# Splitting the opening of a two-layer network kernel by batch halves, and running layer 0's attention slots one batch after the other

## The chip, the cores and the metric

The kernel runs on one core of one Trainium2 chip. Its time is the device time of one execution in microseconds. The engines are TensorE (PE, with its weight loads as PEld), VectorE (DVE), ScalarE (ACT), GpSimd (POOL) and SyncE (SP), which here only issues transfers. Each runs its own list of instructions in order, and they meet through semaphores.

## The reference

The input x is 2 batches of 1024 tokens with 128 features. Layer 0 normalises x and feeds the result xn to two branches that are added to x. One is a test-time-training MLP: a scan over the tokens takes a gradient step per token on (W1, b1, W2, b2), and the trained MLP is applied to x W_Q. The other is a block of causal attention with 16 heads of 8 features and a mixture of four experts. Its head part is what the change touches:

```python
h = _rms(x, n1_w)
heads = lambda w_: (h @ w_.T).reshape(B, T, HEADS, HD).transpose(0, 2, 1, 3)
q = _rms(heads(wq), qn_w)          # each head of 8 features by its own root mean square, times a weight
k = _rms(heads(wk), kn_w)
v = heads(wv)
scores = jnp.einsum('bhqd,bhkd->bhqk', q, k) * HD ** (-0.5)
...
attn = jax.nn.softmax(scores, axis=-1)
```

Layer 1 normalises again and adds an attention of 16 heads of 64 features and a mixture of eight experts.

## The kernel before

Tokens lie on the 128 partitions, 16 tiles of 128 tokens (8 a batch). The **front** loads x in two halves and the weights W0 in one transfer, makes constants on POOL, normalises (`norm`, lines 1239 to 1254 on DVE and 1020 to 1026 on ScalarE), turns XN into XT on TensorE, sums squares per token (`rms`, line 1260), makes q, k, v of all heads (line 1904), evicts them with a scale per token into `QKV` (line 1038), squares (1044), sums per head (1281), takes roots (1049) and reciprocals (1287, 1297), and multiplies by the inverse and the weights. Attention is computed on a rounded high part and a low remainder: `HI` (line 1059) and `LO` (line 1294). For batch 0 the three products are on DVE (1289 to 1291); for batch 1 they, its high and its low part are on POOL, behind the keys, queries and tokens of slot 0 (lines 907 to 917).

Then come eight **slots** of attention, each with 4 heads of one batch; slot s has batch s % 2 and heads group s // 2. A slot's order is written out by hand (`SLOT_HEAD`, `SLOT`, `SLOT_TAIL`), merging three streams: the training steps of two chunks of tokens ("t"), the first half of the slot's own attention ("f": transposes of keys `tk`, of queries `tq`, and 48 score pieces `a` whose row maxima DVE takes at lines 1493 and 1496), and the second half of the slot before ("s": scores again, exponentials on ScalarE, the weighted sums and their turning back). POOL stages keys and queries of the next slot (`keys`, `queries`, lines 869 to 881), tokens of the next chunk, and masks diagonal blocks (line 891). `kta` and `tmqs` have two buffers, one per parity of the slot. TensorE may run two score pieces ahead of DVE's maxima. In the training steps the lines to know are 1380 to 1383 (`zb`, `vb`), 1395 (`sl`, after ScalarE's tanh), 1448 (`grc`, the difference) and 1413 (`dd`); 1480 casts turned keys into `kta`, and 1094 is ScalarE's cast of turned queries into `qta` and `qtb`, stacks that POOL clears once (line 834).

After slot 7 follow the rest of layer 0 and layer 1, which the change leaves as they are.

Every engine's first wait is for all constants together:

```python
pool.memset(tmqs[:, :, :, :], 0.0).then_inc(const_ready, 1)   # last of the constants
...
dve.wait_ge(const_ready, N_CONST)
...
dve.wait_ge(x_loaded, 32)                                     # both halves of x
```

Of the kernel before, what the change touches and what calls it, by code (L numbers as in the profile page):

```python
# [7 lines left out]
F32 = mybir.dt.float32  # L8
F32R = mybir.dt.float32r
# [6 lines left out]
P = 128  # L16
# [17 lines left out]
HG = 4  # L34
# [29 lines left out]
W0_AT, W0_N = offsets(W0_PARTS)  # L64
W1_AT, W1_N = offsets(W1_PARTS)
# [16 lines left out]
def program(nc, x_in, w0_in, w1_in, out):  # L82
    with ExitStack() as ctx:
# [28 lines left out]
        HI = pe_[:, :, :, :].rearrange("p h m n -> p (h m n)").rearrange("p (t n) -> p t n", t=NT)  # L112
# [6 lines left out]
        hss, hsd = ots[:, 0, :], ots[:, 1, :]  # L119
        wqkv_n = sb("wqkv_n", [P, 3 * D])  # L120
# [123 lines left out]
        x_loaded, w0_loaded, w1_loaded = sem("x_loaded"), sem("w0_loaded"), sem("w1_loaded")  # L244
        const_ready = sem("const_ready")
# [58 lines left out]
        LAST = [3, NB - 1]  # L304
        TRIPS = B * H0 // HG
# [369 lines left out]
        def head_rows(h):  # L675
# [17 lines left out]
        a0_zero, wo_zero = sem("a0_stacks_cleared"), sem("wo_rows_cleared")  # L693
# [13 lines left out]
        def of_batch(b):  # L707

            return slice(b * TB, (b + 1) * TB)

        def head_half(v, b):

            return v[:, b * TB * 32:(b + 1) * TB * 32]

        def head_factors(b):

            def heads_of(lo, hi):
                return QKV[:, of_batch(b), lo:hi].rearrange("p t (h e) -> p t h e", e=HD0)
# [17 lines left out]
        def _(sp):  # L736
            xs = x_in.rearrange("(t p) d -> p t d", p=P)
            sp.dma_start(X[:, 0:TB, :], xs[:, 0:TB, :]).then_inc(x_loaded, 16)
            sp.dma_start(X[:, TB:NT, :], xs[:, TB:NT, :]).then_inc(x_loaded, 16)
            sp.dma_start(W0[:, :], w0_in).then_inc(w0_loaded, 16)  # L740
# [55 lines left out]
        def _(pool):  # L796
# [8 lines left out]
            pool.sem_inc(t_pool.sem, t_pool.per_trip)  # L805
            link(pool.memset(ident[:, :], 0.0))
            for e in range(E1):
                pool.memset(by_place[:, e:e + 1], float(E1 - e)).then_inc(pool_chain, 1)
                count[0] += 1
            link(pool.affine_select(out=ident[:, :], in_=ident[:, :], compare_op=ALU.not_equal, fill=1.0, base=0,  # L810
                                    pattern=[[-1, P]], channel_multiplier=1))
# [11 lines left out]
            link(pool.memset(zero[:, :], 0.0))  # L823
            link(pool.memset(eps[:, 0:1], LN_EPS))
            link(pool.memset(eps[:, 1:2], RMS_EPS))
# [49 lines left out]
            def queries(b, g):  # L875
                tmq = tmqs[:, b, :, :]
# [17 lines left out]
            def slot(s, before, b, g, more):  # L894


                values(before, b, g)
                tokens(1, before)
                diagonals(before, DIAG0[0:4])
                if more:  # L900
                    keys(s + 1, b, g + 1)
                    wait(pool, f0_pe, ("tq2", 1), before)
                    queries(b, g + 1)
                tokens(0, s)
                diagonals(before, DIAG0[4:8])

            keys(0, 0, 0)
            queries(0, 0)
# [10 lines left out]
            keys(1, 1, 0)  # L919
            queries(1, 0)  # L920
            for i in range(TRIPS // 2 - 1):
                slot(i * 2 + 1, i * 2, 0, i, True)
                slot(i * 2 + 2, i * 2 + 1, 1, i, True)
            slot(TRIPS - 1, TRIPS - 2, 0, TRIPS // 2 - 1, False)
# [1485 lines left out]
```

## Time and profile before

| what | value |
|---|---|
| time, median of 3 runs | 1410.28 us (1407.78 to 1412.69) |
| span of the profiled execution, first to last instruction | 1407.5 us |
| TensorE busy | 1292.0 us (92%) |
| DVE busy | 1080.3 us (77%) |
| ScalarE busy | 759.0 us (54%) |
| POOL busy | 344.1 us (24%) |

The profiled execution is known by its span alone, which leaves out what lies before the first and after the last instruction; it is 2.8 us under the median of the runs. Busy times are shares of the whole span and mix the stages: the front (up to about 48 us), slot 0 (to about 108 us), slots 1 to 7 (to about 565 us) and the rest have different limits. So the stage is read first, and in it which wait ends last.

### The profile page before, as it was taken

How to read it: one execution, taken by the hardware profiler on the slowest of the kernel's cores; microseconds unless marked ns; L12 is line 12 of the kernel's file. 1: busy time of each engine (PE TensorE's matmuls, PEld its weight loads, DVE VectorE, ACT ScalarE, POOL GpSimd, SP SyncE). 2: the span in 40 equal slices, each digit the busy share in tenths (PEclk: the TensorE clock that was granted, in tenths of full speed). 3: DMA queues.
4: the chain of work that ended last, by engine and by line, in shares of the span. 5: the costliest groups of instructions: out<-in, count | busy, mean ns of one | idle time of the engine just before them, and what ended most of it. 6: DMA issues, size and time to landing. Idle time of an engine off the chain costs nothing. (4 is left out here: it accounts for less than half of the span.)

```text
span 1407.5 us, 26515 instructions
## 1 busy us (share of the span) xinstructions
PE 1292.0 (92%) x8834; PEld 987.0 (70%) x8834; DVE 1080.3 (77%) x3367; ACT 759.0 (54%) x1647; POOL 344.1 (24%) x464
## 2 busy tenths in 40 slices
PE   4389999999999999979985898999999999999997
PEld 2367777777777777656554676678788888888776
DVE  4988888989898989463237876788777887787776
ACT  3316465555555555634332565666666666666664
POOL 4501011111111010100005166433221233333264
PEclk9589999999999999999997999999999999999999
DMA  2000000000000000010000320202221012220012
GB/s 103 1 1 1 1 1 1 1 1 2 1 1 1 1 1 1 1 46 0 0 0 0 90 68 30 70 1 61 61 61 41 28 54 61 61 61 9 9 33 59
DMA packets 39554, 36.21 MB, mean 26 GB/s; under 512 B 2304, under 2 KB 38144, under 8 KB 39168
## 3 DMA queue, kind: packets, MB, share of 16 engines
q1 hardware_dynamic: 37376, 30.36, 7.2%
q0 software_dynamic: 2048, 4.20, 1.0%
q8 instruction: 71, 1.16, 0.3%
q14 instruction: 59, 0.48, 0.1%
HBM read 26.17 MB, written 8.39 MB: 25 GB/s over the span
## 5 line engine op out<-in xcount | busy, mean ns | idle before, releaser
L1103 ACT ACTIVATE pe_<-PS 128x512 f32<-128x512 f32 (+3 forms) x384 | 176.0, 488 | 138.8 <-PE PS L2113 134.4
L1819 DVE CUSTOM_DVE_ANT_0 PS<-PS,mask_row 128x128 f32<-128x128 f32 (+7 forms) x256 | 193.8, 765 | 48.3 <-PE PS L2264 46.2
L1171 ACT ACTIVATE PN<-PS,NM 128x128 f32<-128x128 f32 (+7 forms) x256 | 189.2, 740 | 74.4 <-DVE NM L1819 42.8
L2271 PE MATMUL PS<-ident,PN 128*128 128x128 f32 x1152 | 176.5, 276 | 11.6 <-DVE pe_ L1827 7.4
L2263 PE MATMUL PS<-KA,QA 128*128 128x512 f32 (+3 forms) x384 | 157.5, 411 | 16.7 <-ACT PN L1171 6.4
L2271 PEld LDWEIGHTS PS<-ident,PN 128*128 128x128 f32 x1152 | 135.8, 141 | 49.5 <-issue 30.5
L2093 PE MATMUL PS<-kta,qta 128*128 128x512 f32 (+3 forms) x384 | 149.4, 416 | 10.7 <-DVE tmqs L1493 6.8
L2113 PE MATMUL PS<-qtb,kta 128*128 128x512 f32 (+3 forms) x384 | 133.0, 385 | 0.9 <-ACT pe_ L1103 0.9
L891 POOL TENSOR_SCALAR_AFFINE_SELECT pe_<-pe_ 128x512 f32<-128x512 f32 x64 | 41.1, 642 | 362.5 <-ACT pe_ L1103 362.5
L2264 PE MATMUL PS<-KB,QA 128*128 128x512 f32 (+3 forms) x384 | 129.1, 349 | 0.0
L1493 DVE CUSTOM_DVE_ANT_0 PS<-PS,W 128x128 f32<-128x128 f32 (+3 forms) x256 | 124.7, 494 | 2.8 <-PE PS L2093 1.5
L984 POOL CAST KA<-RAW 64x512 fp32r<-64x512 f32 x64 | 39.3, 613 | 356.9 <-DVE RAW L1841 330.4
L2093 PEld LDWEIGHTS PS<-kta,qta 128*128 128x128 f32 x384 | 74.0, 196 | 51.8 <-DVE NMH L1496 15.5
L1179 ACT ACTIVATE pe_<-PS 128x512 f32<-128x512 f32 (+3 forms) x136 | 68.0, 515 | 71.1 <-PE PS L2271 70.4
L1179 ACT ACTIVATE PTB<-PS 128x512 f32<-128x512 f32 (+3 forms) x136 | 68.0, 514 | 66.5 <-PE PS L2271 65.8
L2263 PEld LDWEIGHTS PS<-KA,QA 128*128 128x128 f32 x384 | 73.9, 192 | 32.7 <-issue 18.5
L990 POOL TENSOR_TENSOR KB<-RAW,KA 64x512 fp32r<-64x512 f32 x64 | 92.3, 1442 | 4.3
L1496 DVE TENSOR_REDUCE NMH<-PS 128x1 f32<-128x512 f32 x128 | 87.7, 685 | 3.1 <-PE PS L2093 2.7
L2113 PEld LDWEIGHTS PS<-qtb,kta 128*128 128x128 f32 x384 | 69.3, 190 | 25.0 <-issue 12.0
L2130 PE MATMUL PS<-pe_,arena 128*32 128x512 f32 (+3 forms) x768 | 81.8, 498 | 0.0
L2264 PEld LDWEIGHTS PS<-KB,QA 128*128 128x128 f32 x384 | 74.1, 193 | 9.8 <-issue 4.1
L1855 DVE TENSOR_TENSOR QA<-RAW,QA 64x512 fp32r<-64x512 f32 x64 | 62.6, 979 | 15.4 <-POOL QA L978 14.1
(309 smaller groups left out, 2917.3 us busy)
## 6 DMA issues: line engine op xcount, KB each, us to landing
W<-w SPq DMA_DIRECT2D x40, 384.0 KB, 4.2
W<-by_expert SPq DMA_DIRECT2D x10, 256.0 KB, 5.0
expert_out<-YS SPq DMA_DIRECT2D x10, 256.0 KB, 2.3
W<-w SPq DMA_DIRECT2D x1, 2508.0 KB, 10.9
by_expert<-WOZ SPq DMA_DIRECT2D x2, 1024.0 KB, 6.9
W<-w SPq DMA_DIRECT2D x1, 1536.0 KB, 6.0
X<-x SPq DMA_DIRECT2D x2, 512.0 KB, 4.9
out<-X SPq DMA_DIRECT2D x2, 512.0 KB, 3.2
```

The lines of the kernel that those rows point to most:

```text
L990: ins = pool.tensor_tensor(KB[rows, b, h, cols], RAW[rows, 1, cols], KA[rows, b, h, cols].bitcast(F32), ALU.subtract)
L1103: act.activation(pe_[:, h, n % 2, 0:w], PS[:, 4 + h % 2, 0:w], ACT.Exp, scale=HD0 ** -0.5)\
L1171: act.activation(prob_rows(u, r), scores_of(u), ACT.Exp, bias=NM[:, u:u + 1], scale=-1.0, accum_out=SM[:, r % 2, u:u + 1]).then_inc(score_ ...
L1179: act.activation(dst, src, ACT.Copy).then_inc(turned_a, 1)
L1493: dve.tensor_tensor_reduce(piece, piece, mask_row0[:, 512 - w:512], -1.0, -MASKED, ALU.add, ALU.min, dst).then_inc(f0_dve.sem, 1)
L1496: dve.tensor_reduce(dst, piece, AX.X, ALU.max, negate=True).then_inc(f0_dve.sem, 1)
L1819: dve.tensor_tensor_reduce(scores_of(u), scores_of(u), mask_row[:, S - w:S], -HD1 ** -0.5, -MASKED, ALU.add, ALU.min, NM[:, u:u + 1]).then ...
L2093: ins = pe.matmul(PS[:, bank, 0:w], qta[:, h, i * P:(i + 1) * P], kta[:, b, 512 * k:512 * k + w], start=True, stop=True)
L2113: ins = pe.matmul(PS[:, 4 + h % 2, 0:w], kta[:, 1 - b, j * P:(j + 1) * P], qtb[:, h, q0:q0 + w], start=True, stop=True)
L2263: pe.matmul(piece, query, KA[:, b, h, lo:lo + n], start=True, stop=False)
L2264: ins = pe.matmul(piece, query, KB[:, b, h, lo:lo + n], start=False, stop=True)
L2271: ins = pe.transpose(PS[:, ring_bank[item, r], (j - 4 * k) * P:(j - 4 * k + 1) * P], prob_rows(u, r)[:, j * P:(j + 1) * P], ident[:, :])
```

## The change

Constants and loads get a semaphore each (`eps_ready`, `zero_ready`, `ident_ready`, one per half of x), and W0 is loaded in two parts, the mixture's weights second. ScalarE takes a first Sqrt of a constant and clears `qta`; POOL clears `qtb` later with a memset. Normalisation is done per batch; the sum of squares per token is taken as variance times inverse deviation squared. The head norms go in quarters of four tiles, ordered by hand on DVE and ScalarE, with the high part written in place of `LO`. The slots run batch 0 first (slots 0 to 3), then batch 1 (slots 4 to 7). Batch 1's products leave POOL: on DVE ahead of score piece 8, slot 1 makes its two inverse products, slot 2 its four weight products, slot 3 its two low parts; ScalarE makes the two high copies at the start of slot 3. POOL waits for batch 1's low parts (`hlo` at 4) before it stages the keys of slots 4 and on.

```diff
+W0_FIRST = W0_AT["e0_up"][0]
...
-        HI = pe_[:, :, :, :].rearrange("p h m n -> p (h m n)").rearrange("p (t n) -> p t n", t=NT)
+        inv1 = sb("inv1", [P, TB * 32])
...
+        LATE_HIGH, LATE_AT = 3, 8
...
+        def of_half(b, k):
+            return slice(b * TB + 4 * k, b * TB + 4 * k + 4)
+        def inverse_of(b, k):
+            return inv1[:, 4 * k * 32:(4 * k + 4) * 32] if b else head_quarter(hss, b, k)
+        def batch0(s):
+            return s // (TRIPS // B)
+        def group0(s):
+            return s % (TRIPS // B)
...
-            sp.dma_start(W0[:, :], w0_in).then_inc(w0_loaded, 16)
+            for b in range(B):
+                sp.dma_start(X[:, b * TB:(b + 1) * TB, :], xs[:, b * TB:(b + 1) * TB, :]).then_inc(x_loaded[b], 16)
+            sp.dma_start(W0[:, 0:W0_FIRST], w0_in[:, 0:W0_FIRST]).then_inc(w0_loaded, 16)
+            sp.dma_start(W0[:, W0_FIRST:], w0_in[:, W0_FIRST:]).then_inc(mix_loaded, 16)
...
+            link(pool.memset(eps[:, 0:1], LN_EPS))
+            pool.memset(eps[:, 1:2], RMS_EPS).then_inc(eps_ready, 1)
+            pool.memset(zero[:, :], 0.0).then_inc(zero_ready, 1)
...
-            for stack in (qta, qtb):
-                ins = pool.tensor_copy(stack[:, :, :], zero[:, :].unsqueeze(2).broadcast_to([P, HG, S]))
-            ins.then_inc(a0_zero, 1)
...
-            pool.wait_ge(xt_done[0], NC)
+            pool.wait_ge(xt_done[0], 3)
...
+            pool.memset(qtb[:, :, :].bitcast(F32), 0.0).then_inc(b0_zero, 1)
+            pool.wait_ge(xt_done[0], NC)
             pool.wait_ge(first_kv, 1)
-            pool.wait_ge(hlo, 1)
+            pool.wait_ge(hlo, 2)
...
+                if s + 1 < TRIPS:
+                    if batch0(s + 1):
+                        pool.wait_ge(hlo, 4)
+                    keys(s + 1, batch0(s + 1), group0(s + 1))
                     wait(pool, f0_pe, ("tq2", 1), before)
+                    queries(s + 1, batch0(s + 1), group0(s + 1))
...
-            pool.wait_ge(hinv, 1)
-            by_head, by_qn, by_kn = head_factors(1)
-            link(pool.tensor_tensor(by_head[0], by_head[0], by_head[1], ALU.mult))
-            link(pool.tensor_tensor(by_qn[0], by_qn[0], by_qn[1], ALU.mult))
-            link(pool.tensor_tensor(by_kn[0], by_kn[0], by_kn[1], ALU.mult))
-            raw, high = QKV[:, of_batch(1), 0:2 * D], HI[:, of_batch(1), :]
-            link(pool.tensor_copy(high.bitcast(F32R), raw))
-            pool.tensor_tensor(LO[:, of_batch(1), :], raw, high, ALU.subtract).then_inc(hlo, 1)
-            pool.wait_ge(hlo, 2)
...
-            act.wait_ge(const_ready, N_CONST)
...
+            act.wait_ge(eps_ready, 1)
+            act.activation(rms_sd[:, 0:1], eps[:, 0:1], ACT.Sqrt).then_inc(act_chain, 1)
+            act.wait_ge(zero_ready, 1)
+            act.copy(qta[:, :, :], zero[:, :].unsqueeze(2).broadcast_to([P, HG, S])).then_inc(a0_zero, 1)
+            for b in range(B):
+                act.wait_ge(ln_var[0], TB * (b + 1))
+                act.activation(sd[:, b * TB:(b + 1) * TB], mv[:, b * TB:(b + 1) * TB, 1], ACT.Sqrt, bias=eps[:, 0:1])\
+                    .then_inc(ln_sd[0], 1)
...
+            def high(b, k):
+                act.wait_ge(hnorm, 2 * b + k + 1)
+                act.copy(LO[:, of_half(b, k), :].bitcast(F32R), QKV[:, of_half(b, k), 0:2 * D]).then_inc(hhi, 1)
+            turned_tokens(0)
+            act.wait_ge(rms_ss[0], 1)
+            act.activation(rms_sd[:, :], ssq[:, :], ACT.Sqrt, bias=eps[:, 1:2]).then_inc(rms_sq[0], 1)
+            turned_tokens(1)
+            turned_tokens(2)
+            turned_tokens(3)
+            act.wait_ge(rms_ready, 1)
+            evict(range(0, 4))
+            square(0, 0)
+            evict(range(4, 8))
+            square(0, 1)
+            root(0, 0)
+            evict(range(8, 10))
+            root(0, 1)
+            evict(range(10, 12))
+            square(1, 0)
+            high(0, 0)
+            evict(range(12, 14))
+            high(0, 1)
+            evict(range(14, 16))
+            square(1, 1)
+            root(1, 0)
+            root(1, 1)
...
             act.wait_ge(a0_zero, 1)
+            act.wait_ge(b0_zero, 1)
...
+            for s in range(1, TRIPS):
+                if s == LATE_HIGH:
+                    high(1, 0)
+                    high(1, 1)
+                slot(SLOT, s, s - 1)
...
-            dve.wait_ge(const_ready, N_CONST)
...
+            for b in range(B):
+                dve.wait_ge(x_loaded[b], 16)
+                for t in range(b * TB, (b + 1) * TB):
+                    ins = dve.bn_stats(stats[:, t, :], X[:, t, :])
+                link(ins)
+                for t in range(b * TB, (b + 1) * TB):
+                    dve.bn_aggr(mv[:, t, :], stats[:, t, :]).then_inc(ln_var[0], 1)
+            for b in range(B):
+                dve.wait_ge(ln_sd[0], b + 1)
+                link(dve.reciprocal(rstd[:, b * TB:(b + 1) * TB], sd[:, b * TB:(b + 1) * TB]))
+                for t in range(b * TB, (b + 1) * TB):
+                    dve.tensor_scalar(XN[:, t, :], X[:, t, :], mv[:, t, 0:1], rstd[:, t:t + 1], ALU.subtract,
+                                      ALU.mult).then_inc(ln_done[0], 1)
+            link(dve.tensor_tensor(ssq[:, :], mv[:, :, 1], rstd[:, :], ALU.mult))
+            dve.tensor_tensor(ssq[:, :], ssq[:, :], rstd[:, :], ALU.mult).then_inc(rms_ss[0], 1)
             dve.wait_ge(w0_loaded, 16)
             dve.tensor_scalar(wqkv_n[:, :], w0("wqkv"), w0("n1"), None, ALU.mult).then_inc(qkv_w, 1)
-            rms(0)
...
+            def by_inverse(b, k):
+                by_head = head_factors(b, k)[0]
+                link(dve.tensor_tensor(by_head[0], by_head[0], by_head[1], ALU.mult))
+            def by_weights(b, k):
+                _, by_qn, by_kn = head_factors(b, k)
+                dve.tensor_tensor(by_qn[0], by_qn[0], by_qn[1], ALU.mult).then_inc(hscale, 1)
+                dve.tensor_tensor(by_kn[0], by_kn[0], by_kn[1], ALU.mult).then_inc(hscale, 1)
+                dve.wait_ge(hscale, 4 * b + 2 * k + 2)
+                dve.sem_inc(hnorm, 1)
+            def low(b, k):
+                dve.wait_ge(hhi, 2 * b + k + 1)
+                dve.tensor_tensor(LO[:, of_half(b, k), :], QKV[:, of_half(b, k), 0:2 * D], LO[:, of_half(b, k), :],
+                                  ALU.subtract).then_inc(hlo, 1)
+            head_sums(0, 0)
+            head_inverse(0, 0)
+            by_inverse(0, 0)
+            head_sums(0, 1)
+            by_weights(0, 0)
+            head_inverse(0, 1)
+            by_inverse(0, 1)
+            by_weights(0, 1)
+            low(0, 0)
+            head_sums(1, 0)
+            low(0, 1)
+            head_sums(1, 1)
+            head_inverse(1, 0)
+            head_inverse(1, 1)
+            dve.wait_ge(const_ready, N_CONST)
...
                 for r in order:
+                    if r == ("a", LATE_AT):
+                        for k in range(2):
+                            if s == 1:
+                                by_inverse(1, k)
+                            elif s == 2:
+                                by_weights(1, k)
+                            elif s == LATE_HIGH:
+                                low(1, k)
...
-            pe.wait_ge(const_ready, N_CONST)
+            pe.wait_ge(ident_ready, 1)
...
+            pe.wait_ge(const_ready, N_CONST)
             pe.wait_ge(first_xc, 1)
...
-            pe.wait_ge(hlo, 1)
+            pe.wait_ge(hlo, 2)
...
+            pe.wait_ge(mix_loaded, 16)
             with pe.Fori(0, NC) as c:
```

## Rows read from the trace of the kernel before

**Rows 1.** The page: the span, and the granted clock in 40 slices

```profile
span 1407.5 us, 26515 instructions
...
PEclk9589999999999999999997999999999999999999
```

**Rows 2.** Slots 1 and 7: us, busy PE, PEld, DVE, ACT, POOL, granted clock, DMA

```profile
107.60:172.90 65.30, 64.01 (x459) 47.57 (x458) 58.09 (x216) 36.76 (x78) 8.73 (x20) 1.00 0.00 1
...
499.50:564.70 65.20, 63.77 (x464) 47.91 (x462) 58.15 (x218) 35.91 (x76) 6.51 (x13) 1.00 0.01 1
```

**Rows 3.** Timeline of DVE, front: start, duration, line, operation, idle before it

```profile
10.09 3.19 DVE L1244 BATCH_NORM_STATS2 stats<-X 128x6 f32<-128x128 f32 x16 [10.09 <-POOL tmqs L831]
...
16.49 4.70 DVE L1252 TENSOR_SCALAR XN<-X,mv,rstd 128x128 f32<-128x128 f32 x16
...
21.56 0.28 DVE L1260 CUSTOM_DVE_ANT_0 arena<-XN 128x128 f32<-128x128 f32 x1
...
34.85 1.75 DVE L1287 RECIPROCAL ots<-ots 128x256 f32<-128x256 f32 x1 [0.57 <-ACT ots L1049]
...
38.97 1.22 DVE L1290 TENSOR_TENSOR arena<-arena,W 128x1024 f32<-128x1024 f32 x1
...
43.56 2.28 DVE L1294 TENSOR_TENSOR arena<-arena,pe_ 128x2048 f32<-128x2048 f32 x1
...
48.94 0.69 DVE L1480 CAST kta<-PS 128x512 fp32r<-128x512 f32 x1
```

**Rows 4.** Timeline of ScalarE, front, slot 0, and the start of slot 3

```profile
14.56 1.28 ACT L1022 ACT_TABLE_LOAD   x1 [14.56 <-DVE mv L1247]
...
21.76 0.59 ACT L1026 COPY XT<-PS 128x512 f32<-128x512 f32 x1 [0.44 <-PE PS L1893]
25.16 0.31 ACT L1030 ACTIVATE rms_sd<-ssq,eps 128x16 f32<-128x16 f32 x1 [2.81 <-DVE ssq L1260]
25.79 4.16 ACT L1038 ACTIVATE arena<-PS,rms_r 128x384 f32<-128x384 f32 x8 [0.32 <-DVE rms_r L1268]
...
41.48 1.90 ACT L1059 CAST pe_<-arena 128x2048 fp32r<-128x2048 f32 x1 [2.84 <-DVE arena L1291]
...
50.84 2.38 ACT L1094 CAST qta<-PS 32x512 fp32r<-32x512 f32 x4 [0.30 <-PE PS L2078]
...
239.08 1.27 ACT L1103 ACTIVATE pe_<-PS 128x512 f32<-128x512 f32 x2 [1.68 <-PE PS L2113]
```

**Rows 5.** Timeline of SP's queue, and the instructions on X: landing

```profile
0.82 0.45 SPq L738 DMA_DIRECT2D X<-x  x1
1.33 0.57 SPq L739 DMA_DIRECT2D X<-x  x1
...
DMA to landing us min/median/max: 4.3/4.9/5.5
```

**Rows 6.** Timeline of DVE, slot 0, and line 1382 once more in slot 1

```profile
50.00 2.29 DVE L1382 TENSOR_SCALAR vb<-kvs,st 128x128 f32<-128x128 f32 x1
...
59.56 4.46 DVE L1413 SCALAR_TENSOR_TENSOR dd<-th,du 128x128 f32<-128x128 f32 x1
63.94 0.68 DVE L1480 CAST kta<-PS 128x512 fp32r<-128x512 f32 x1
...
109.14 0.28 DVE L1382 TENSOR_SCALAR vb<-kvs,st 128x128 f32<-128x128 f32 x1
```

**Rows 7.** Timeline of POOL: one stack's clear; first and last of five products

```profile
13.67 3.60 POOL L834 CAST qtb<-zero 128x4096 fp32r<-128x4096 f32 x1
...
48.46 3.75 POOL L912 TENSOR_TENSOR arena<-arena,ots 128x2048 f32<-128x2048 f32 x1
...
59.37 4.50 POOL L917 TENSOR_TENSOR arena<-arena,pe_ 128x2048 f32<-128x2048 f32 x1
```

**Rows 8.** The page's costliest groups: busy, mean ns of one, idle before

```profile
L891 POOL TENSOR_SCALAR_AFFINE_SELECT pe_<-pe_ 128x512 f32<-128x512 f32 x64 | 41.1, 642 | 362.5 <-ACT pe_ L1103 362.5
```

**Rows 9.** Timeline of TensorE: the first transposes of slot 0

```profile
47.20 1.09 PE L2078 MATMUL PS<-ident,arena 128*128 128x128 f32 x4 [1.70 <-POOL arena L873]
```

More of the change, by code:

```diff
@@ L873, in keys, with queries @@
                 pool.tensor_copy(put(tmk, 2 * HD0), heads(QKV, b, g, D)).then_inc(s0_keys, 1)
-            def queries(b, g):
-                tmq = tmqs[:, b, :, :]
+            def queries(trip, b, g):
+                tmq = tmqs[:, trip % 2, :, :]
                 pool.tensor_copy(put(tmq, 0), heads(QKV, b, g, 0))
@@ L1106, in _ @@
             slot(SLOT_HEAD, 0, None)
-            act.wait_ge(hlo, 2)
-            for i in range(TRIPS // 2 - 1):
-                slot(SLOT, i * 2 + 1, i * 2)
-                slot(SLOT, i * 2 + 2, i * 2 + 1)
-            slot(SLOT, TRIPS - 1, TRIPS - 2)
+            for s in range(1, TRIPS):
+                if s == LATE_HIGH:
+                    high(1, 0)
+                    high(1, 1)
+                slot(SLOT, s, s - 1)
             slot(SLOT_TAIL, TRIPS, TRIPS - 1)
@@ L1469, in _, with slot @@
             dve.wait_ge(first_copy, 1)
-            def slot(order, s, before, b, g):
-                kta_, tmq = kta[:, b, :], tmqs[:, b, :, :]
+            def slot(order, s, before):
+                kta_, tmq = kta[:, s % 2, :], tmqs[:, s % 2, :, :]
                 for r in order:
+                    if r == ("a", LATE_AT):
[6 more added lines that the diff above has]
+                                low(1, k)
                     if r[0] == "t":
@@ L1514, in slot @@
                                           .broadcast_to([P, 4, HG, HD0]), ALU.mult).then_inc(s0_dve.sem, 1)
-            slot(SLOT_HEAD, 0, None, 0, None)
-            dve.wait_ge(hlo, 2)
-            for i in range(TRIPS // 2 - 1):
-                slot(SLOT, i * 2 + 1, i * 2, 1, i)
-                slot(SLOT, i * 2 + 2, i * 2 + 1, 0, i)
-            slot(SLOT, TRIPS - 1, TRIPS - 2, 1, TRIPS // 2 - 1)
-            slot(SLOT_TAIL, TRIPS, TRIPS - 1, 0, TRIPS // 2 - 1)
+            slot(SLOT_HEAD, 0, None)
+            for s in range(1, TRIPS):
+                slot(SLOT, s, s - 1)
+            slot(SLOT_TAIL, TRIPS, TRIPS - 1)
             dve.wait_ge(t_dve.sem, t_dve.at((1, "b2c"), TRIPS - 1))
@@ L1899, in _, with heads_in @@
             pe.wait_ge(qkv_w, 1)
-            for t in range(NT):
-                pe.wait_ge(xt_done[0], t // 4 + 1)
-                if t >= 4:
-                    pe.wait_ge(qkv_done, t - 3)
-                pe.matmul(PS[:, 4 + t % 4, 0:3 * D], XT[:, t * P:(t + 1) * P], wqkv_n[:, :], start=True, stop=True)\
-                    .then_inc(qkv_ps, 1)
+            def heads_in(ts):
+                for t in ts:
+                    pe.wait_ge(xt_done[0], t // 4 + 1)
+                    if t >= 4:
+                        pe.wait_ge(qkv_done, t - 3)
+                    pe.matmul(PS[:, 4 + t % 4, 0:3 * D], XT[:, t * P:(t + 1) * P], wqkv_n[:, :], start=True, stop=True)\
+                        .then_inc(qkv_ps, 1)
+            heads_in(range(NT))
             def mm(*args, **kw):
@@ L2057, in turn_bank_freed, with slot @@
                     wait(pe, f0_act, ("qa" if kind == "tq" else "qb", half, HG - 1), s)
-            def slot(order, s, before, b):
+            def slot(order, s, before):
+                b = s % 2
                 for r in order:
@@ L2133, in slot @@
                         ins.then_inc(s0_pe.sem, 1)
-            slot(SLOT_HEAD, 0, None, 0)
-            for i in range(TRIPS // 2 - 1):
-                slot(SLOT, i * 2 + 1, i * 2, 1)
-                slot(SLOT, i * 2 + 2, i * 2 + 1, 0)
-            slot(SLOT, TRIPS - 1, TRIPS - 2, 1)
-            slot(SLOT_TAIL, TRIPS, TRIPS - 1, 0)
+            slot(SLOT_HEAD, 0, None)
+            for s in range(1, TRIPS):
+                slot(SLOT, s, s - 1)
+            slot(SLOT_TAIL, TRIPS, TRIPS - 1)
             pe.wait_ge(s0_dve.sem, s0_dve.at(("zt", 1), TRIPS - 1))
```

123 lines of the change are left out of this document (45 added, 78 removed).

## The prediction

> **What bounds the kernel now.** I read the page first. The span is 1407.5 us, and TensorE's granted clock, at 0.9 or more nearly everywhere else, is 0.5 in the second slice of 35 us and 0.8 in the third, so the opening stretch is where something is odd [rows 1]. Next the busy time of each engine per layer-0 slot: seven stretches of 65.3 us in which TensorE is busy 64 us and DVE 58 us [rows 2]. Both are nearly full, DVE's 7 us of idle being short waits; so any work added to DVE inside a slot is dear, and any moved out of the front is only a gain if the front's own chain shortens. Third the timeline up to the first cast of slot 0 (line 1480, 48.94 us), on DVE [rows 3] and on ScalarE [rows 4]. It is one chain: DVE sits until the last constant (10.09), then statistics, the Sqrt table load, normalisation, 16 sums of squares, 16 evictions, the head norms, and the casts and subtractions, nearly without overlap. Fourth DVE in slot 0, where instructions of 0.28 us elsewhere take 2.29 and 4.46 us [rows 6], exactly while POOL makes batch 1's head products, 48.46 to 63.87 [rows 7]. Those two stretches are what the change touches.
>
> **The front, step by step.** DVE no longer waits for the constants but for its half of x. The loads start at 0.82 and 1.33 and land 4.3 and 5.5 us later [rows 5]: 5.1 and 6.8. Statistics and their aggregation take 4.4 us for 16 tiles (10.09 to ScalarE's release at 14.56) [rows 3, 4], so 2.2 a batch: batch 0 is done at 7.3, batch 1 at 9.5. The table load (1.28) and a clear of `qta` on ScalarE are put ahead of this. The clear has 4096 elements a partition and POOL's row says 3.60; ScalarE's cast of 2048 took 1.90, so 3.8 [rows 4, 7]. Started near 1.2, both end at 6.5, under the loads and statistics; without that cover they cost up to 5.1.
> Then reciprocal (0.25, estimated from the 1.75 of 256 columns, most of it fixed cost), 8 tiles of XN at 4.70/16 = 0.29 each [rows 3], 2.35 in all, and the same for batch 1: 12.1 and 14.7. The 16 sums of squares (21.56 to 25.16, 3.6 us) become two products on 16 columns, about 0.4: 15.1; the root 0.31: 15.4 [rows 3, 4]. The last three copies of XT (0.59 each, [rows 4]) stand behind the root, so the first eviction starts at 17.2 instead of 25.79: 8.6 us sooner.
> From there DVE and ScalarE alternate on quarters. Prices: four evictions 2.1 (4.16/8 each), square or high copy of 1024 elements 0.95 (half of 1.90), sum, inverse product and low each 1.2 (the 128x1024 product is 1.22, the subtraction 2.28/2), two weight products 1.3, reciprocal 0.9 (1.75/2), root 0.3 [rows 3, 4]. Evictions and square end at 20.2, sums 21.4; ScalarE goes on with four evictions and a square and takes the root only at 23.6; reciprocal 24.5, product 25.7, second sums 26.9, its root 27.2, weights 28.2, reciprocal 29.1, product 30.4, weights 31.7, high copy 32.7; DVE then low, sums of batch 1, low: 35.5 releases POOL (it was 45.84, the end of line 1294 [rows 3]). DVE still has sums, two reciprocals, a clear and g1 ahead of its first cast: 1.2 + 0.9 + 0.9 + 1.4 (the clear and g1 are what the old 3.1 us from 45.84 to 48.94 hold beside a reciprocal of 1.75), so 39.9. POOL's keys, from 45.84 to the first transposes at 47.20, and those transposes (1.09, [rows 9]) take 2.5 us together and fit in these 4.4. **Front: 48.94 - 39.9 = 9.0 us gained.** Nearly all comes from ahead of the evictions; the quarters only trade one wait for another (ScalarE's in-order list holds roots behind evictions). Bounds: 6, if x lands a us later or a quarter more is queued wrongly; 11, if the head part also overlaps.
>
> Hidden parts: clearing `qtb` on POOL (3.6, [rows 7]) runs from about 17, while POOL has nothing else until 35.5; the kv copy that waits for it comes near 37. W0 in two loads adds one issue on SP, whose queue is empty until layer 0 ends. The batch-major order moves POOL's and DVE's addresses only: 0. `const_ready` is now waited on at about 35 and was set at 10.
>
> **Slot 0.** From the first cast to the second (line 1480) DVE takes 15.0 us now, 48.94 to 63.94 [rows 3, 6]. Instructions there are stretched by the five POOL instructions: `vb` 2.29 against 0.28 in slot 1, `dd` 4.46 [rows 6]. With POOL's products gone, what is late next is ScalarE's four casts into `qta`, 50.84 to 53.22 [rows 4], which free the bank for the next four transposes (1.09, [rows 9]): the second cast could start at 54.4, 9.5 sooner; TensorE then has not used the stall to get three groups of products ahead, so I take 9.0. **Slot 0: 9.0 gained**, bounds 7 and 10.5 (15.0 less some 4.5, its 13 instructions at 0.28 to 0.68). The rest of slot 0 runs partly at the lower clock, 1.2 GHz [rows 1]; I leave it as it is. A mean of 0.8 over the third slice is some 14 us at that level; as DVE is busy there for most of the time too, I let a fifth of it, 3 us, be lost or won.
> A rule of the Trainium skill bears here (SBUF — State Buffer, Who interferes with whom): a DVE instruction with two SBUF inputs contends with a GpSimd instruction that reads SBUF, and whoever starts first holds the port for the whole instruction. It explains the stretched rows, but it also speaks against the change: the products that return in slots 1 to 3 are such DVE instructions, and POOL reads SBUF there. By it those eight instructions could each wait for one POOL instruction, at most 0.64 each, and the net gain below would be 5 us smaller.
>
> **Slots 1 to 3.** DVE gets, ahead of score 8, two inverse products (2 x 1.22), four weight products of half that size (about 2.6 with their wait) and two subtractions (2.3): 7.4 us [rows 3]. In slot 1 this falls at 123.60 of the old clock, where mask selects of 642 ns run on POOL [rows 8]. Behind it on DVE stand scores 8 and on, and the training step's `g3`; TensorE waits for the score banks two ahead and for `g3`, so the stop reaches it at once. Of DVE's 7 us idle per slot [rows 2], the waits for ScalarE's tanh repeat and can't be won back; only waits for TensorE can, which I put at 0.3 a slot. I take 6.5; bounds 0 and 7.4, nearer the upper since both engines are full. ScalarE gets two high copies (1.9) at the start of slot 3. At a slot's start it is idle 1.7 us (239.08, [rows 4]), so 0.3; bounds 0 and 1.9. POOL waits for batch 1's low parts in slot 3 before it stages slot 4's keys; behind it stand queries, one chunk of tokens and late mask selects, none due for a quarter slot: 0.
>
> **Sum.** 9.0 + 9.0 - 6.5 - 0.3 = 11.2 us off the profiled span of 1407.5: 1396.3. The median of the runs is 1410.28, 2.8 above that span, so 1399.1 as timed.
>
> **Rivals.**
> (a) The inserted products are absorbed: cost 0 to 2 in place of 6.8. For it: 7 us idle per slot. Against: DVE works through one list in order, so an idle moment later in the slot helps only where it was a wait for work that the stop lets finish. Time 1410.3 - 18 + 2 = 1394.
> (b) Full price and port waits: 7.4 + 1.9 + up to 5 for eight instructions held by 0.64 us POOL instructions, 14.3: 1410.3 - 18 + 14.3 = 1406.6; half of the waits gives 1404. For it: a `dd` of 4.46 shows how long a hold can be. Against: POOL is busy only 8.7 of 65.3 us in a slot [rows 2].
> (c) The change does not do what it says in slot 0: not POOL's products but the low clock and the ScalarE to TensorE chain set it, and only 3 come back: 1410.3 - 12 + 6.8 = 1405.1, within what can't be told from no change. Against: the stretched rows begin and end with POOL's.
> (d) Slower: each inserted stop lets TensorE's granted clock fall to 1.2 GHz, as it did within slot 0 (0.5 and 0.8 in its slices, [rows 1]). TensorE is busy 64 of 65.3 us in a slot [rows 2], so a us at half clock loses up to 0.5. The gain is gone at 23 us of such clock in slots 1 to 3, 11.2/0.5; beyond 31 the kernel is measurably slower, and at 40 the time is 1410.3 - 11.2 + 20 = 1419. Against: a stop of 2.5 us in a full slot is small, and every slice of the slots stands at 0.9 or more [rows 1].
>
> **How the numbers follow.** A measurement of this kernel tells about 0.3% (4.2 us) from no change, so faster ends at 1406.1. Forecast (1395 to 1403) 0.58, (a) 0.16, (b) 0.12, (c) 0.08, (d) 0.06. Of (b) 0.03 and of (c) 0.06 lie within 0.3%, of (d) 0.01: same 0.10, slower 0.05, faster 0.85. The range takes the front's and slot 0's bounds, the absorbed products below and (b) above: 1391 to 1407.
>
> **What will show it.** First eviction near 17 (wrong if past 20), first cast of slot 0 near 40, the second cast 5 to 6 us behind the first, instead of 15. Slots 1, 2 and 3 of about 67.6 us each, slots 4 to 7 of 65.3 as before. If slots 1 to 3 stay 65.3, (a); if the clock row of them is below 1, (d); if DVE's new products take more than 1.3 us, (b). The forecast is wrong if ScalarE's list makes the quarters slower than the halves, or if something queued behind POOL's new wait is due sooner than I read.

## The result and the profile after

The median went from 1412.69 to 1406.06 us (five runs of each on one chip), a ratio of 0.9951 [0.993, 0.9973]: 6.6 us, 0.5%, faster. One of the five runs of before took 3181.86 us and does not enter the ratio, which goes by fast runs alone; the median of its other four (the three that gave 1410.28, and 1414.71) is 1411.49, by which the gain is 5.4. I had forecast 11.2. The change's profiled execution has a span of 1404.2, 3.3 below that of [rows 1], and 1405.97 as timed. That before's median stands further above its profiled span (1412.69 against 1407.5) than the change's does (1406.06 against 1404.2) is the other half of the 6.6. In every run on record whose span is known the time is 1.7 to 1.9 us above the span, so before's profiled execution took about 1409.3 (an estimate from this): it was faster than its median, and my 2.8 between span and median held part of that.

The page after, span and granted clock in 40 slices, beside [rows 1]:

```profile
span 1404.2 us, 26518 instructions
...
PEclk9699999999999999989997999999999999999999
```

The second slice rose from 0.5 to 0.6 and the third from 0.8 to 0.9; at this width little else shows: a slice behind the slots, near 650 us, goes from 0.9 to 0.8. DVE's timeline in the front and slot 0 of the kernel after (start, duration, line, operation, idle before it), beside [rows 3, 6]:

```profile
4.99 1.65 DVE L1296 BATCH_NORM_STATS2 stats<-X 128x6 f32<-128x128 f32 x8 [4.99 <-DMA X<-x]
...
34.26 1.22 DVE L1350 TENSOR_TENSOR arena<-arena 128x1024 f32<-128x1024 f32 x1
...
40.00 0.69 DVE L1558 CAST kta<-PS 128x512 fp32r<-128x512 f32 x1
...
41.07 0.27 DVE L1452 TENSOR_SCALAR vb<-kvs,st 128x128 f32<-128x128 f32 x1
...
43.89 0.28 DVE L1483 SCALAR_TENSOR_TENSOR dd<-th,du 128x128 f32<-128x128 f32 x1
45.49 0.69 DVE L1558 CAST kta<-PS 128x512 fp32r<-128x512 f32 x1 [1.31 <-PE PS L2161]
```

ScalarE's first evictions, same kernel, beside [rows 4]:

```profile
16.51 2.59 ACT L1052 ACTIVATE arena<-PS,rms_r 128x384 f32<-128x384 f32 x4 [0.35 <-PE PS L1983]
```

First eviction 16.51 (forecast 17.2), low parts done at 35.5 (35.5), first cast 40.00 (39.9), the second 5.49 behind it (5 to 6), `vb` and `dd` at 0.27 and 0.28 instead of 2.29 and 4.46. At the start of slot 1 the kernel is 19.1 us ahead of before, where I had 18.0. From there it gives back. DVE's timeline after, the products that the change put ahead of score 8 in slots 1, 2 and 3:

```profile
104.50 2.87 DVE L1337 TENSOR_TENSOR arena<-arena,inv 128x1024 f32<-128x1024 f32 x2
...
173.84 0.69 DVE L1342 TENSOR_TENSOR arena<-arena,W 128x512 f32<-128x512 f32 x1
174.44 0.69 DVE L1343 TENSOR_TENSOR arena<-arena,W 128x512 f32<-128x512 f32 x1
175.63 0.89 DVE L1342 TENSOR_TENSOR arena<-arena,W 128x512 f32<-128x512 f32 x1 [0.51 <-DVE arena L1343]
176.44 0.88 DVE L1343 TENSOR_TENSOR arena<-arena,W 128x512 f32<-128x512 f32 x1
...
244.77 2.36 DVE L1350 TENSOR_TENSOR arena<-arena 128x1024 f32<-128x1024 f32 x2
```

TensorE's timeline at the same places: it waits for DVE's `g`, which stands behind the products:

```profile
107.96 0.49 PE L1989 MATMUL PS<-sl,g 128*128 128x128 f32 x2 [2.74 <-DVE g L1486]
...
108.83 0.79 PE L1989 MATMUL PS<-g,grc 128*128 128x128 f32 x2
...
112.29 0.39 PE L1989 MATMUL PS<-g,grc 128*128 128x128 f32 x2
...
178.07 0.58 PE L1989 MATMUL PS<-sl,g 128*128 128x128 f32 x1 [3.51 <-DVE g L1486]
...
247.59 0.49 PE L1989 MATMUL PS<-sl,g 128*128 128x128 f32 x2 [2.10 <-DVE g L1486]
```

And the clock behind the stops: windows of 4 us of the kernel after (columns as in [rows 2]; the granted clock is the third value from the right), then one slot's length each, from POOL's copy of a slot's value rows to that of the next:

```profile
104.00:108.00 4.00, 1.26 (x12) 1.10 (x10) 3.93 (x9) 0.89 (x4) 2.34 (x4) 1.00 0.00 0
108.00:112.00 4.00, 4.00 (x19) 2.56 (x20) 2.27 (x9) 0.59 (x2) 1.43 (x5) 0.59 0.00 0
...
176.00:180.00 4.00, 1.93 (x8) 1.90 (x9) 3.16 (x10) 0.00 (x0) 2.70 (x6) 0.62 0.01 2
180.00:184.00 4.00, 4.00 (x22) 2.78 (x21) 2.42 (x9) 1.01 (x2) 0.00 (x0) 0.52 0.00 0
...
248.00:252.00 4.00, 4.00 (x21) 2.54 (x21) 2.23 (x8) 1.01 (x2) 1.77 (x6) 0.58 0.00 0
...
156.21:227.15 70.94, 66.06 (x461) 50.04 (x462) 61.46 (x223) 35.91 (x77) 9.57 (x21) 0.95 0.00 1
227.15:295.82 68.67, 65.54 (x461) 48.98 (x462) 60.46 (x221) 37.78 (x79) 9.70 (x20) 0.98 0.01 1
295.82:361.36 65.54, 63.85 (x461) 47.95 (x462) 58.54 (x219) 35.91 (x77) 8.72 (x21) 1.00 0.00 1
```

In the three rows with 4.00 us busy TensorE does not idle, it is slow: a pair of 128-column matmuls takes 0.79 at 1.2 GHz and 0.39 at 2.4. The clock is at 1.2 GHz for 3.4 us behind the stop of slot 1, for 6.8 at that of slot 2 (from 177.0, 1.1 us before TensorE goes on), and for 3.4 behind that of slot 3; before the change no stretch of slots 1 to 7 was below full clock. The slot with slot 2's stop costs 70.94 and that with slot 3's 68.67, against 65.25 and 65.26 before: 5.7 and 3.4 more. Slot 1's takes the lead from 19.1 to 15.3: 3.8. Together 12.9, where my sum had 6.8.

### The profile page after: what moved, and what is told of

Its sections match the earlier page's. It is cut to its first block and busy times, and to the rows that moved or that the text cites. A ratio compares the mean times of both kernels' runs of the same rounds, so it can differ in the third digit from the quotient of the medians.

```text
span 1404.2 us, 26518 instructions
## 1 busy us (share of the span) xinstructions
PE 1298.0 (92%) x8834; PEld 992.0 (71%) x8834; DVE 1075.4 (77%) x3354; ACT 765.6 (55%) x1657; POOL 327.0 (23%) x458
```

## The experiments

All start from the kernel after; a diff is against it. Before's median in the runs of e1 to e4 was 1413.56; the kernel after was not run beside them, so it is compared by medians and by the ratios to before. e5 and e7 to e10 ran once each (1412.81, 1412.43, 1403.12, 1407.81 and 1417.21 us) and are read slot by slot in their profiles.

**e1: without the moved work.** It leaves out batch 1's head products and its high and low parts; slots 4 to 7 compute batch 0's heads again.

```diff
-                    keys(s + 1, batch0(s + 1), group0(s + 1))
+                    keys(s + 1, 0, group0(s + 1))
...
-                if s == LATE_HIGH:
-                    high(1, 0)
-                    high(1, 1)
...
-                    if r == ("a", LATE_AT):
...
```

> Leaves out batch 1's head products, high and low parts altogether (slots 4 to 7 compute batch 0's heads once more), all else as changed. Clock theory (a stop of DVE empties TensorE's list, the granted clock falls, and the slot pays for the stop and for the low clock): slots 1, 2 and 3 of 65.3 us as in the kernel before, no stretch below full clock in them, 12.9 us less than the changed kernel: 1393. Rival (the order of the batches or the front costs the slots something): slots 1 to 3 stay above 65.3 and less than 12.9 comes back, 1396 to 1404.

Measured: 1393.1 us, ratio 0.9865 [0.984, 0.989], span 1390.2; slots 2 to 7 of 65.2 to 65.5 us, no low clock in slots 1 to 7. The theory's 1393 is met. The moved work as placed costs 13.0 us of median (1406.06 - 1393.1; by the ratios 12.1), and the slots' lengths put 12.9 on slots 1 to 3.

**e2: the same work in short pieces.** Two tiles a piece, 0.6 to 0.7 us, four pieces a slot at four places of DVE's list.

```diff
-                    if r == ("a", LATE_AT):
...
+                    if s in (1, 2) and r[0] == "a" and r[1] in (8, 16, 24, 32):
+                        late_piece(s, r[1] // 8 - 1)
+                    elif s == 3 and r[0] == "a" and r[1] in (2, 5, 8, 11):
+                        late_piece(s, r[1] // 3)
```

> The same products cut into pieces of two tiles (0.6 to 0.7 us), four a slot, ahead of scores 8, 16, 24 and 32 in slots 1 and 2, and of 2, 5, 8 and 11 in slot 3. Clock theory: no stretch below full clock in slots 1 to 3, each slot 2.4 to 2.7 us longer than 65.3, about 7.6 in all in place of 12.9: 1400.8. Rival (DVE's work and port waits are all, wherever they stand): slots as long as in the changed kernel, 1406.

Measured: 1399.69 us, ratio 0.991 [0.9889, 0.9931]. The slots with slot 2's and slot 3's pieces, in the windows of e2:

```profile
151.04:218.68 67.64, 64.82 (x461) 48.07 (x462) 60.51 (x223) 35.90 (x77) 9.06 (x20) 1.00 0.00 1
218.68:286.06 67.38, 65.24 (x461) 48.11 (x462) 60.28 (x223) 37.84 (x79) 8.88 (x21) 1.00 0.01 1
```

The clock stays at 1.00 in slots 1 to 7, and the time is a little better than the theory's 1400.8. The pieces cost 1399.69 - 1393.1 = 6.6 us: that is the price I had forecast for the work, paid when its stops are short. The other 6.4 belong to the long stops.

**e3: in a wait that is there anyway.** One tile a piece (0.42 us), put behind DVE's `zh`, where it waits 0.48 us for ScalarE's tanh; high copies on ScalarE at the start of slots 2 and 3.

```diff
+            LATE_PIECES = {0: [("inv", j) for j in range(4)],
+                           1: [("inv", 4 + j) for j in range(4)] + [("weights", j) for j in range(4)],
+                           2: [("weights", 4 + j) for j in range(4)] + [("low", j) for j in range(4)],
+                           3: [("low", 4 + j) for j in range(4)]}
...
                         done(dve.tensor_tensor(zh[:, :, :], PS[:, 0, 0:2 * P].rearrange("p (a n) -> p a n", a=2),
                                                zb[:, :, :], ALU.add))
+                        if late_pieces:
+                            late_piece(*late_pieces.pop(0))
```

> The same products a tile at a time (0.42 us, or two of 0.28), one in each wait of DVE for ScalarE's tanh (0.48 us each): 4 in slot 0, 8 each in slots 1 and 2, 4 in slot 3; one high copy at the start of slots 2 and 3 each. Theory (the cost is DVE's time where it holds others up): the waits hide nearly all, slots 1 to 3 within 1 us of 65.3, 0 to 2 us in all: 1394 to 1396. Rival (DVE's list is full anyway, the waits are no free time): 6 to 7 us remain, 1400.

Measured: 1393.3 us (1391.93 to 1394.55), ratio 0.9865 [0.9846, 0.9885], as fast as with the work left out, and the fastest version that does all the work; I had expected 1394 to 1396. DVE's timeline of e3 around a piece, then windows of its slots:

```profile
94.81 0.42 DVE L1485 TENSOR_TENSOR zh<-PS,zb 128x256 f32<-128x256 f32 x1
95.15 0.42 DVE L1383 TENSOR_TENSOR arena<-arena,inv 128x256 f32<-128x256 f32 x1
95.72 0.49 DVE L1492 SCALAR_TENSOR_TENSOR sl<-th,zh 128x128 f32<-128x128 f32 x2
```

```profile
151.09:216.76 65.67, 63.84 (x461) 47.94 (x462) 61.67 (x231) 36.93 (x78) 8.81 (x20) 1.00 0.01 1
216.76:282.35 65.59, 64.15 (x461) 47.98 (x462) 59.88 (x223) 36.92 (x78) 8.59 (x20) 1.00 0.01 1
```

DVE is busy 61.67 of 65.67 us, more than in any slot of the kernel after (61.46 of 70.94), and nothing is late: `sl` starts 0.91 us behind `zh`, as it does without a piece (0.42 of work and 0.48 of wait).

**e4: batch 1's products back on POOL in slot 0**, in quarters, none in slots 1 to 3.

```diff
+            pool.wait_ge(hinv, 4)
+            for k in range(2):
+                by_head, by_qn, by_kn = head_factors(1, k)
+                link(pool.tensor_tensor(by_head[0], by_head[0], by_head[1], ALU.mult))
...
+                link(pool.tensor_copy(high.bitcast(F32R), raw))
+                pool.tensor_tensor(high, raw, high, ALU.subtract).then_inc(hlo, 1)
...
-                    if r == ("a", LATE_AT):
...
```

> Batch 1's products on POOL in slot 0, ahead of slot 1's keys, as in the kernel before, but in quarters and with the changed front and order; none on DVE or ScalarE in slots 1 to 3. Theory (POOL's products hold DVE in slot 0): second cast of slot 0 some 15 us behind the first in place of 5.5, slots 1 to 3 of 65.3: 12.9 off and 9.5 on, 1402.7. Rival (slot 0 was set by its clock and by ScalarE's casts): 5.5 us between the casts, 1393.

Measured: 1399.86 us, ratio 0.9904 [0.9881, 0.9927]. DVE's timeline in slot 0 of e4, then POOL's:

```profile
40.86 0.69 DVE L1557 CAST kta<-PS 128x512 fp32r<-128x512 f32 x1
...
42.91 1.55 DVE L1472 SCALAR_TENSOR_TENSOR sl<-th,zb 128x128 f32<-128x128 f32 x2
...
48.12 1.84 DVE L1490 SCALAR_TENSOR_TENSOR dd<-th,du 128x128 f32<-128x128 f32 x1
49.88 0.68 DVE L1557 CAST kta<-PS 128x512 fp32r<-128x512 f32 x1
```

```profile
45.43 2.41 POOL L936 TENSOR_TENSOR arena<-arena 128x1024 f32<-128x1024 f32 x1
47.81 2.00 POOL L931 TENSOR_TENSOR arena<-arena,inv 128x1024 f32<-128x1024 f32 x1
```

`dd` starts at 48.12 inside POOL's product of 47.81 to 49.81 and ends 0.15 us behind it. So POOL's products stretch slot 0, in quarters to 9.0 us between the casts (15.0 before), and cost 6.8 us of median against e1, 3.5 of them between the two casts and the rest later in slot 0, where the clock is lower too (0.5 against 0.8 in the page's second slice): less than the 1402.7 that I expected, and not the nothing of rival (c). Beside the kernel after it is also clear that the move itself, as placed, lost: 1399.86 without it, 1406.06 with it (ratios to before 0.9904 and 0.9951).

**e5: how long a stop lets the clock fall.** One reduction with one SBUF input, result unused, ahead of score 8 in slots 4 to 7.

```diff
+                    if r == ("a", LATE_AT) and s >= 4:
+                        n = 2 * (s - 3)
+                        dve.tensor_reduce(inv1[:, 0:32 * n].rearrange("p (t h) -> p t h", t=n),
+                                          QKV[:, 0:n, 0:2 * D].rearrange("p t (h e) -> p t h e", e=HD0), AX.X, ALU.add)
```

> The kernel after, with one VectorE reduction (one SBUF input, its result unused, so no hold on the shared port with GpSimd) put ahead of the score product of tile 8 in each of slots 4, 5, 6 and 7: 512, 1024, 1536 and 2048 elements a partition, by the rate of this kernel's other reductions some 0.68, 1.22, 1.75 and 2.29 us. In the kernel after these slots cost 65.3 to 65.6 us each. My theory, that a stop costs its own length while TensorE's granted clock stays up, and that a stop of 2 us or more lets the clock fall and then costs more than itself: slots 4 and 5 at 66.0 and 66.6, the clock 1.00 behind both; slot 7 at 68.5 to 71 with a stretch of low clock behind its stop; slot 6 decides where between 1.22 and 2.29 us the change lies. The rival, that a stop costs its length whatever it is and the clock fell behind the kernel's stops for another reason (the lengthened GpSimd copies, the late keys): 66.0, 66.6, 67.1 and 67.6, with no low clock in any of them.

TensorE's timeline of e5 at the stops of slots 5, 6 and 7, then its windows in slot 7:

```profile
380.39 0.49 PE L1993 MATMUL PS<-sl,g 128*128 128x128 f32 x2 [0.96 <-DVE g L1486]
...
447.22 0.49 PE L1993 MATMUL PS<-sl,g 128*128 128x128 f32 x2 [1.49 <-DVE g L1486]
...
514.59 0.80 PE L1993 MATMUL PS<-sl,g 128*128 128x128 f32 x2 [2.02 <-DVE g L1486]
```

```profile
510.00:514.00 4.00, 2.40 (x22) 2.17 (x18) 4.00 (x9) 1.02 (x5) 1.32 (x2) 1.00 0.00 0
514.00:518.00 4.00, 3.41 (x18) 2.40 (x19) 2.63 (x12) 0.42 (x1) 0.00 (x0) 0.57 0.00 0
```

Measured: slots 65.80, 66.30, 66.83 and 68.37, against 65.54, 65.55, 65.57 and 65.20 in the kernel after. The reductions of 0.69, 1.21 and 1.75 us cost 0.3, 0.75 and 1.3, about 0.45 less than they last, at full clock; that of 2.28 costs 3.2, with 3.4 us at 1.2 GHz behind it, so such a stretch is worth some 1.3 us. The lower end of 68.5 to 71 was just missed, but the theory held and the rival's 67.6 without low clock did not come.

**e6: the wait for the constants restored.**

```diff
             for b in range(B):
+                dve.wait_ge(const_ready, N_CONST)
                 dve.wait_ge(x_loaded[b], 16)
```

> The kernel after, with VectorE's first work waiting once more for the last of the constants, as it did before the change; all else as in the kernel after. My theory, that the semaphore per load and constant is what moved VectorE's start from 10.09 to 4.99 us and that the whole front hangs on that start: first eviction at about 21 us instead of 16.51, first cast at 44 to 45 instead of 40.00, the median 4 to 5 us above the kernel after (about 1410 to 1411). The rival, that ScalarE's chain or the split of the head factors sets the first cast, and VectorE's start has slack in front of it: first cast within 1.5 us of 40.00 and a median of 1405 to 1408.

Measured: 1409.28 us, 3.2 over the kernel after by medians; by the two ratios to before (0.9989 [0.9976, 1.0003] and 0.9951) it is 5.4. DVE's timeline of e6:

```profile
9.74 1.64 DVE L1297 BATCH_NORM_STATS2 stats<-X 128x6 f32<-128x128 f32 x8 [9.74 <-POOL tmqs L848]
...
43.87 0.69 DVE L1559 CAST kta<-PS 128x512 fp32r<-128x512 f32 x1
...
49.35 0.69 DVE L1559 CAST kta<-PS 128x512 fp32r<-128x512 f32 x1 [1.31 <-PE PS L2162]
```

DVE's start moves by 4.75, the first eviction from 16.51 to 20.78 and the first cast by 3.87, so the front does hang on it, and the rival is false. The first cast and the median came just below the 44 to 45 and the 1410 to 1411 that I expected. The first cast is not the same in every execution: in the ten profiles with the edit kept it lies between 39.09 and 41.25, so the 3.87 is good to a us or so. Undone alone, this one edit takes back half or more of the change's 6.6 us. What of the rest of the front comes from the sums of squares, the halves and the quarters was not tested apart.

**e7 and e9: length or port.** Unused two-input products or one-input reductions of 1024 elements: one product in slot 4, two reductions in slot 5, two products in slot 6 (e7); e9 has `if s == 6` in place of `if s == 5`.

```diff
+                    if r == ("a", LATE_AT) and 4 <= s <= 6:
+                        for k in range(1 if s == 4 else 2):
+                            if s == 5:
+                                dve.tensor_reduce(inv1[:, 128 * k:128 * k + 128].rearrange("p (t h) -> p t h", t=4),
+                                                  QKV[:, 4 * k:4 * k + 4, 0:2 * D].rearrange("p t (h e) -> p t h e", e=HD0),
+                                                  AX.X, ALU.add)
+                            else:
+                                dve.tensor_tensor(LO[:, 4 * k:4 * k + 4, :], QKV[:, 0:4, 0:2 * D], QKV[:, 4:8, 0:2 * D],
+                                                  ALU.mult)
```

> The kernel after, with VectorE work whose result is unused ahead of score 8: one product of two SBUF inputs (1024 elements, 1.22 us by its like in the front) in slot 4, two reductions of one SBUF input (2 x 1.21) in slot 5, two products of two SBUF inputs (2 x 1.22) in slot 6. My theory, that the stop in slot 1 was lengthened from 2.44 to 2.87 us because a two-input product and GpSimd's work on SBUF hold each other up, and that the low clock comes from the length of the stop alone: slot 5's reductions take 1.21 each and GpSimd's key copy beside them stays at 0.40, slot 6's products take 1.3 or more each with a GpSimd copy or mask select above 1 us beside them; slot 4 costs 0.8 to 1.2 over 65.5, slots 5 and 6 cost 3 to 4 each, with a low clock behind both. The rival, that the held ports are what brings the low clock: slot 5 costs 2.0 with the clock at 1.00, slot 6 costs 3.5 or more with the low clock.

> The run with the two kinds of input once more, with slots 5 and 6 exchanged: two products of two SBUF inputs in slot 5, two reductions of one SBUF input in slot 6 (slot 4 as it was, one product). There a stop of TensorE of 2.08 us behind the reductions was followed by no low clock and slot 5 cost 1.9, one of 2.10 us behind the products was followed by 3.4 us of it and slot 6 cost 3.0. If the held port decides: now slot 5 costs 3.0 with low clock and slot 6 1.9 without. If a stop of about 2.1 us is near the edge and its moment decides: any outcome is possible, and a low clock behind the reductions, or none behind the products, refutes the port.

POOL's timeline of e7 beside the two reductions, and beside the two products:

```profile
380.06 0.63 POOL L907 TENSOR_SCALAR_AFFINE_SELECT pe_<-pe_ 128x512 f32<-128x512 f32 x1 [2.12 <-ACT pe_ L1137]
...
447.50 1.69 POOL L907 TENSOR_SCALAR_AFFINE_SELECT pe_<-pe_ 128x512 f32<-128x512 f32 x1 [2.12 <-ACT pe_ L1137]
```

TensorE's timeline of e9 behind the products (slot 5), and behind the reductions (slot 6):

```profile
380.18 0.49 PE L1998 MATMUL PS<-sl,g 128*128 128x128 f32 x2 [2.10 <-DVE g L1486]
...
447.61 0.80 PE L1998 MATMUL PS<-sl,g 128*128 128x128 f32 x2 [2.08 <-DVE g L1486]
```

In e7 slot 5 cost 1.9 without a fall and slot 6 3.0 with one, which is the kind of outcome that the port rival had forecast (3.5 or more for slot 6), and not mine. e9 turns the inputs round and the result stays with the slots: the products in slot 5 cost 1.9 at full clock (0.49 a pair), although they held a mask select for 1.68 us; the reductions in slot 6 hold nothing and cost 2.9, with the clock at 1.2 GHz (0.80). The held port does not decide.

**e10: the same stop four times**, two reductions in each of slots 4 to 7.

```diff
+                    if r == ("a", LATE_AT) and s >= 4:
+                        for k in range(2):
+                            dve.tensor_reduce(inv1[:, 128 * k:128 * k + 128].rearrange("p (t h) -> p t h", t=4),
...
```

> The kernel after with the same two reductions of one SBUF input (2.34 us together, no hold on a port) ahead of score 8 in each of slots 4, 5, 6 and 7, so that the same stop of some 2.1 us comes four times at different moments. If the held port decides whether the clock falls: no low clock behind any of the four, each slot 1.9 longer than in the kernel after. If the moment decides: some of the four have a stretch of low clock behind them and cost 3 or more, some have none and cost 1.9.

TensorE's timeline of e10 in slot 6, then its window there, then its slot 2, which is that of the kernel after:

```profile
450.20 0.69 PE L1994 MATMUL PS<-sl,g 128*128 128x128 f32 x2 [2.08 <-DVE g L1486]
...
450.00:454.00 4.00, 3.80 (x19) 2.69 (x20) 2.67 (x10) 0.42 (x1) 1.34 (x5) 0.57 0.01 2
...
153.92:224.00 70.08, 65.23 (x461) 49.09 (x462) 61.25 (x223) 35.86 (x77) 9.56 (x21) 0.98 0.01 1
```

All four stops of 2.08 us were followed by 3.4 us of low clock; the slots took 68.67, 68.50, 68.50 and 68.47. That refutes the port again, but the mixture that I expected of four moments did not come. In slots 4 to 7 of the experiments seven of nine stops of 2.02 to 2.10 us brought a fall, none of the five of 0.42 to 1.49 did. The kernel's own three stops are in seven profiles (after and e5 to e10), and low clock came at all 21. At slot 2's it lasted 6.8 us in five of them and 3.4 in two (e7 and e10): there the slot took 70.11 and 70.08 instead of the 70.67 to 70.94 of after, e5, e8 and e9, with the same code.

**e8: the kernel after once more.**

> The kernel after once more, unchanged, for what its spread is made of. If the stretches of low clock behind the stops in slots 1 to 3 belong to the stops, they are at the same three places again (near 108.7, 177.0 and 248.7 us). If the stretch near 897 us in layer 1 belongs to the change, it is there again too; if it comes and goes, it may be missing, and then the span is about 1402 instead of 1404.2.

Its span was 1401.4. Low clock came at the three stops again, from 106.6 (3.4 us), 174.9 (6.8) and 246.5 (3.4). A fourth stretch, in layer 1, did not. The window of the kernel after first, then that of e8:

```profile
897.00:901.00 4.00, 4.00 (x19) 3.69 (x18) 2.97 (x6) 2.54 (x6) 2.02 (x3) 0.57 0.00 0
```

```profile
895.00:899.00 4.00, 3.89 (x30) 3.54 (x29) 3.24 (x10) 2.39 (x6) 0.48 (x1) 1.00 0.00 0
```

Between 855 and 905 us the kernel after loses 2.7 us on e8, and 2.3 on before, whose profiled execution lacks the stretch too. So it comes and goes with the same code, and the 2.3 us are no price of the change that these runs can show. TensorE's timeline just ahead of it, in the kernel after and then in e8:

```profile
895.74 0.47 PE L2345 MATMUL PS<-KA,QA 128*128 128x512 f32 x1 [3.78 <-issue]
...
892.16 0.47 PE L2345 MATMUL PS<-KA,QA 128*128 128x512 f32 x1 [2.37 <-issue]
```

The same pause is 1.4 us longer where the stretch comes; POOL's work on `KA` ahead of it waited 2.42 us for a DMA transfer instead of 1.38. In the twelve profiles this pause is 3.09 to 4.35 us in the seven with the stretch, and 2.31 to 2.71 in the five without it. So 1.4 of the 2.7 are the pause itself and 1.3 are left for the clock.

## Why the prediction came out as it did

The direction was right, and the time lies in the range (1391 to 1407), but in part by luck: it is not in the 1395 to 1403 of the main forecast. The range's upper end was put there for rival (b)'s port waits, of which little came, and the low clock of rival (d), for which it had no room, filled the place. By the prediction's own signs slots 1 to 3 were to take about 67.6 us and took about 69 (65.25 and the 3.8), 70.94 and 68.67, and the signs of (b), products over 1.3 us, and of (d), a clock below 1, both came. Step by step, against the profiled span that I forecast (1396.3, measured 1404.2):

- **Front, 9.0: right.** 48.94 to 40.00 is 8.94, with the marks on the way within 0.7 us. e6 shows that DVE's start carries 3.9 of it; the other 5 were not undone one by one.
- **Slot 0, 9.0: right, a little small.** The lead grew from 8.9 to 19.1, so 10.2, inside the bounds of 7 to 10.5. e4 shows that POOL's products were the main cause, and so rival (c) false. The clock has a part that I left open: with the same slot 0, from its first cast to slot 1's, e2 takes 47.7 us with 8.6 of them at 1.2 GHz and the kernel after 50.4 with 20.9; before took 60.6 with 34.4.
- **Slots 1 to 3, "I take 6.5" and 0.3: the term that was mis-sized, 12.9 measured.** The mechanism, a stop on DVE that reaches TensorE at once, was right, and e2 found the price of the work itself at 6.6. What failed is that I priced the stop as lost time alone and kept its effect on the clock for rival (d), where I set it aside as "a stop of 2.5 us in a full slot is small". It is not too small: stretches of 3.4, 6.8 and 3.4 us at 1.2 GHz came at the three stops, in both executions of the kernel after. By e5 a stop costs its DVE time less 0.45 and low clock costs about 0.35 us a us (1.3 for 3.4 in e5, 1.1 in e7's and 1.0 in e9's slot 6 against slot 5). For stops of 2.87, 3.67 (173.84 to the next score at 177.51) and 2.36 this gives 7.5, and for the 12.5 us of low clock that lie behind the stops 4.4: an estimate of 11.9 of the 12.9.
- **Port waits, rival (b): real, but small.** In slot 1 the pair took 2.87 instead of 2.35 and in slot 2 the four took 3.5 instead of my 2.6: about 1.4 us, where the rule gave up to 5. The Trainium skill (SBUF — State Buffer, Who interferes with whom) says that a DVE instruction with two SBUF inputs contends with a GpSimd instruction that reads SBUF, and that one with at most one SBUF input, outside its 2-port modes, does not. The traces agree: 1.69 beside the two-input products against 0.63 beside the one-input reductions for the same mask select in e7.
- **Rival (a), absorbed: false as the work was placed**, and my argument against it held; but e3 shows that DVE's idle time could take it. I had written that the waits for tanh "can't be won back". They can be filled.
- **Batch-major order, 0:** two slots took 65.54 and 65.55 instead of 65.25, 0.6 in all. I have not looked for its cause, and it need not be the order: before has a slot of 65.55 too (slot 6), and e6, with the order of the kernel after, has 65.24 and 65.25 in slots 4 and 6.

The differences add up: +0.1 front, -1.2 slot 0, +6.1 slots 1 to 3, +0.6, and +2.3 from layer 1's stretch are the 7.9 between 1396.3 and 1404.2.

## What to carry to other kernels

Price an instruction that is inserted on a helper engine by the longest pause that it makes on TensorE, not by its sum: here the same work cost 13 us in pauses of 2 to 3.5 us, 6.6 in pieces of 0.6 to 0.7, and nothing measurable in pieces of 0.42 inside waits of 0.48. Look for waits on another engine's latency that repeat, and cut the work to fit them, before putting it at one place in an ordered list. And read the granted clock behind each stop in windows of a few us; the page's slices of 35 us showed none of it.

## What the runs showed of the hardware

A single pause of TensorE of 2.0 to 3.5 us, in slots where it is otherwise busy some 97% of the time (63.85 of 65.54 us), was enough for the granted clock to go to 1.2 GHz for 3.4 or 6.8 us, beginning within 1.6 us of the pause's end, though TensorE was busy behind it; the pauses of 0.42 to 1.49 us left it at 2.4 GHz. At about 2.1 us it went either way in slots 4 to 7 (seven of nine), and in e10, where the pause comes every slot, each time. The same two reductions with the same pause of 2.08 us in slot 5 brought no fall in e7 and one in e10, so neither the length nor the inputs decide there. In layer 1, where TensorE is less full (12.55 of 17.00 us from 880 to 897), the pauses of 2.31 to 2.71 us brought no fall and those of 3.09 to 4.35 did. I supposed that the moment at which the pause falls decides; that was only argued, and what decides stays open.
